# Shared expert computed from kept transposed rows beside the routing; routed results scattered tile by tile

## The diff under test

The shared expert is computed in another form. The normalized rows, transposed by chunk for the logits, are all kept (2048 columns); the up products have the weights as the stationary side and 512 tokens as columns, so that their result is already transposed for the down product. 16 such units (4 chunks x 4 slices of the inner width) are put between the logits, the prefix sums and the scatter; VectorE's multiplications and updates for them are put between its routing steps. Each row that is scattered carries its token's number in a 129th word. Each of the 23 routed tiles' results is scattered by GpSimd straight to its tokens' rows; after the last, four plain loads bring them back. Rows of the sorted list that no token fills carry a number beyond the last token; this list of empty rows (1.5 MB) is now written before the second attention instead of after the first one's statistics. Loops are written out. In two places the next queries' rows stand between the updates, not behind them.

```diff
+            def up(g):
+                c, f = g // FK, g % FK
+                pe.wait_ge(s_sg, past(g - 2))
+                pe.wait_ge(s_sm, past(g - 2))
+                xc = xcols[:, c * CW:(c + 1) * CW]
+                pe.matmul(bank[4 + g % 2][:], wmoe[:, NE, f * P:(f + 1) * P], xc, start=True, stop=True)
+                pe.matmul(bank[6 + g % 2][:], wmoe[:, NE, FF + f * P:FF + (f + 1) * P], xc, start=True, stop=True).then_inc(s_sh, 1)
             columns(0)
...
+            columns(1)
+            logits(0)
+            up(0)
+            columns(2)
+            logits(1)
+            up(1)
+            columns(3)
+            logits(2)
+            up(2)
+            logits(3)
+            up(3)
             pe.wait_ge(s_dve1, DVE1["onehot"])
             hot = rt[:, 2].rearrange("p b e -> p (b e)")
+            pe.matmul(bank[2][:, 0:P], C["before"], hot, start=True, stop=True)
+            pe.matmul(bank[2][:, P:2 * P], ones_sq[:], hot, start=True, stop=True).then_inc(s_pe1, 1)
+            for g in range(FK, NC * FK):
+                up(g)
+                if g % FK == 0:
+                    moe_shared_down_pe(pe, g // FK - 1)
+
+        def moe_shared_down_pe(pe, c):
+            pe.wait_ge(s_sm, past(FK * c + FK - 1))
+            pe.wait_ge(s_su, past(c - 1))
+            for k in range(CB):
+                for f in range(FK):
+                    mm = pe.matmul(bank[3][:, k * P:(k + 1) * P], shared_slot(FK * c + f)[:, k * P:(k + 1) * P],
+                                   wmoe[:, NE, 2 * FF + f * P:2 * FF + (f + 1) * P], start=f == 0, stop=f == FK - 1)
+            mm.then_inc(s_so, 1)
```

VectorE's routing, and the updates after the routed tiles:

```diff
+            dve.tensor_copy(rowx_token, C["token"].unsqueeze(2))
+            mul(0)
+            mul(1)
...
             dve.tensor_tensor(hot, eq, of_batch(rs[:, 0, :]), ALU.is_equal).then_inc(s_dve1, 1)
+            mul(2)
             dve.wait_ge(s_pe1, PE1["prefix"])
...
             dve.wait_ge(s_dve1, DVE1["prefix_read"])
+            mul(3)
...
             ch.step(dve.tensor_reduce(tiles, cm, AX.X, ALU.add))
+            mul(4)
+            update(0)
...
+            ch.step(dve.tensor_scalar(start, start, float(P), None, ALU.mult))
+            mul(5)
...
+            for g in range(6, NC * FK):
+                mul(g)
+                if g % FK == 0:
+                    update(g // FK - 1)
+            update(NC - 1)
...
+        def moe_update(dve, ch, c):
+            dve.wait_ge(s_yl[c], 16)
+            xc = x_sb[:, c * CB:(c + 1) * CB, :]
+            dve.tensor_tensor(xc, xc, ygath[:, c * CB:(c + 1) * CB, :], ALU.add).then_inc(s_xup, CB)
+            dve.wait_ge(s_xup, past(upd(ST_MOE, c * CB + CB - 1)))
+            dve_stats_of(dve, ch, range(c * CB, (c + 1) * CB))
```

TensorE's order of the routed tiles:

```diff
+            pe.wait_ge(s_sm, past(NC * FK - 1))
+            e = {n: expert(pe, n) for n in range(2)}
+            pe_tileT(pe, 0)
+            pe_tileT(pe, 1)
+            moe_shared_down_pe(pe, NC - 1)
+            pe_up(pe, 0, e[0])
+            pe.wait_ge(s_su, past(NC - 1))
+            for j in range(NX + 1):
+                if j + 1 < NX:
+                    pe_up(pe, j + 1, e[j + 1])
+                if j + 2 < NX:
+                    pe_tileT(pe, j + 2)
+                if j > 0:
+                    pe_down(pe, j - 1, e.pop(j - 1))
+                if j + 2 < NX:
+                    e[j + 2] = expert(pe, j + 2)
+                if j < NX:
+                    pe_gT(pe, j)
```

Loads, scatters, empty rows, and the order of queries and updates:

```diff
+        def moe_sp(sp):
+            sp.wait_ge(s_scat, 16 * B)
+            for n in range(NX):
+                sp.wait_ge(s_xtp, past(n - 2))
+                if n >= NR:
+                    sp.wait_ge(s_placed[n % 2], 16 * ((n - NR) // 2 + 1))
+                sp.dma_start(xr[:, n % NR, :], rows_dram[n]).then_inc(s_rl[n % 2], 16)
+                if n in (3, 5):
+                    sp_load(sp, 2, n // 4, 1)
+            for u in range(2):
+                sp.wait_ge(s_placed[u], 16 * ((NX + 1 - u) // 2))
             for c in range(NC):
+                sp.dma_start(ygath[:, c * CB:(c + 1) * CB, :],
+                             y_dram[c * CW:(c + 1) * CW].rearrange("(b t) d -> t b d", t=P)).then_inc(s_yl[c], 16)
             for c in range(2, NC):
                 sp_load(sp, 2, c, 1)
+
+        def empty_rows_pool(pool):
+
+            pool.wait_ge(s_lo, past(RMS_JOBS + K_JOBS - 1))
+            pool.wait_ge(s_vb[2], past(NC - 1))
+            for u in range(2):
+                pool.wait_ge(s_vst[u], past_dma((3 * NC - 1) // 4))
+            pool.memset(empty, 0.0).then_inc(s_empty, 1)
+            pool.wait_ge(s_empty, 1)
+            pool.tensor_copy(empty.bitcast(U32).rearrange("p (n w) -> p n w", w=RW)[:, :, P:RW],
+                             C["no_token"].unsqueeze(2)).then_inc(s_empty, 1)
+            pool.wait_ge(s_empty, 2)
+            pool.dma_start(rows_dram.rearrange("n t w -> t n w"), empty.rearrange("p (n w) -> p n w", w=RW)).then_inc(s_zero, 16)
...
+            for n in range(NX):
+                pool.wait_ge(s_yo, past(n))
+                pool.indirect_dma_start(y_dram, bass.IndirectOffsetOnAxis(ap=xr_token[:, n % NR, :], axis=0),
+                                        yo[:, n % 2, :], None).then_inc(s_placed[n % 2], 16)
...
-        def queries_dve(dve, l):
+        def queries_dve(dve, l, update):
             bias = colbias[:, 2 * l:2 * l + 1]
-            dve_rows(dve, ST_ATT[l], 0)
+            update(0)
             for c in range(NC):
                 if c + 1 < NC:
-                    dve_rows(dve, ST_ATT[l], c + 1)
-                dve_mid(dve, qjob(l, c), bias)
+                    update(c + 1)
+                dve_rows(dve, ST_ATT[l], c)
+                if c > 0:
+                    dve_mid(dve, qjob(l, c - 1), bias)
+            dve_mid(dve, qjob(l, NC - 1), bias)
```

More of the change, by code:

```diff
@@ L29 @@
 NX = B + NE - 1
-NT = B + NX
-T1 = B // 2
-T2 = T1 + NX
+RW = P + 1
+NR = 6
 EPS = 1e-5
@@ L275, in build_program @@
         pos = sb("pos", [P, B], U32)
-        pos_y = sb("pos_y", [P, B], U32)
-        xr = sb("xr", [P, 2, P])
+        xr = sb("xr", [P, NR, RW])
+        xr_token = xr[:].bitcast(U32)[:, :, P:RW]
+        empty = spare[:, 4 * B * P:4 * B * P + NX * RW]
+        rowx_words = k_own[:].rearrange("p u h b t -> p (u h b t)").bitcast(F32)[:, 0:B * RW]
+        rowx = rowx_words.rearrange("p (b w) -> p b w", w=RW)
+        rowx_token = rowx_words.bitcast(U32).rearrange("p (b w) -> p b w", w=RW)[:, :, P:RW]
         xs = sb("xs", [P, 2, P])
@@ L353, in build_program @@
         s_w5, s_w7, s_zero = sem("s_w5"), sem("s_w7"), sem("s_zero")
-        s_rows, s_scat = sem("s_rows"), sem("s_scat")
-        s_gath = [sem(f"s_gath{c}") for c in range(NC)]
+        s_scat = sem("s_scat")
+        s_placed = [sem("s_placed_even"), sem("s_placed_odd")]
+        s_yl = [sem(f"s_yl{c}") for c in range(NC)]
+        s_sh, s_sg, s_sm, s_so, s_su = (item(f"s_shared_{k}") for k in ("h", "g", "m", "o", "u"))
+        s_lgp, s_empty = sem("s_logits"), sem("s_empty")
         s_rl = [item("s_rl_even", 16), item("s_rl_odd", 16)]
@@ L1467, in twist_dve, with twist_update @@
                     dve.tensor_tensor(cols, cols, tws[:, u, :], ALU.add).then_inc(s_cyc, 1)
-            for c in range(NC):
-                dve_update_chunk(dve, ch, st, c, RP_CORR + 2 * NC + c)
+        def twist_update(dve, ch, c):
+            dve_update_chunk(dve, ch, ST_TWIST, c, RP_CORR + 2 * NC + c)
         def twist_pe(pe):
@@ L1592, in bitw_pe_transpose, with shared_slot, mul, update @@
             mm.then_inc(s_pe1, 1)
-        RP_MOE = RP_CORR + 3 * NC
+        def shared_slot(g):
+            return tbuf[:, g % 6] if g % 6 < 4 else tws[:, g % 6 - 4]
         def moe_route_dve(dve, ch):
             st = ST_MOE
+            def mul(g):
+                dve.wait_ge(s_sg, past(g))
+                dve.tensor_tensor(shared_slot(g), shared_slot(g), bank[6 + g % 2][:], ALU.mult).then_inc(s_sm, 1)
+            def update(c):
+                dve.wait_ge(s_so, past(c))
+                xc = flat(x_sb[:, c * CB:(c + 1) * CB, :])
+                dve.tensor_tensor(xc, xc, bank[3][:], ALU.add).then_inc(s_su, 1)
             for c in range(NC):
                 rstd_ready(dve, norm(st), c)
-                for k in range(CB):
-                    b = c * CB + k
-                    ins = dve.tensor_scalar(xall[:, b, :], x_sb[:, b, :], mv[:, b, 0:1], rstd[:, b:b + 1],
+                for b in range(c * CB, (c + 1) * CB):
+                    ins = dve.tensor_scalar(rowx[:, b, 0:P], x_sb[:, b, :], mv[:, b, 0:1], rstd[:, b:b + 1],
                                             ALU.subtract, ALU.mult)
                 ins.then_inc(s_xn, 1)
+            dve.tensor_copy(rowx_token, C["token"].unsqueeze(2))
+            mul(0)
+            mul(1)
             lg, eq, hot, tot, sa, sbb, cmp, tmp = (rt[:, k] for k in range(8))
[L1610 to L1614, removed]
+            dve.wait_ge(s_lgp, 1)
```

(108 more changed lines are left out.)

119 lines of the change are left out of this document (31 added, 88 removed).

## The computation

```python
def geglu(x, w1, w2, w3):
    return jax.nn.gelu(x @ w1, approximate=False) * (x @ w2) @ w3
xf = x.reshape(-1, C)                      # 2048 x 128, after a layer norm
shared = geglu(xf, w1s, w2s, w3s)          # w1s, w2s: 128 x 512, w3s: 512 x 128
logits = xf @ Wg                           # 8 experts
idx = jnp.argmax(logits, axis=-1)
final = jnp.zeros_like(xf)
for e in range(N_EXPERTS):
    y = geglu(xf, W1[e], W2[e], W3[e])
    final = final + jnp.where((idx == e)[:, None], y, 0.0)
return (shared + final).reshape(B, T, C)   # added to x
```

## Baseline

| | before |
|---|---|
| time, median of 3 | 714.99 us |
| the profiled execution: time / span | 715.15 us / 713.3 us |
| TensorE busy (matmul) | 576.8 us, 81% |
| VectorE busy | 444.6 us, 62% |
| ScalarE busy | 332.3 us, 47% |
| GpSimd busy | 128.6 us, 18% |
| chain that ended last | PE 57%, DVE 25%, issue 8%, ACT 6%, DMA 2% |
| mean granted TensorE clock | 0.839 of full speed |

### Its profile

How to read it: one execution, slowest core, us unless ns; L and a number is a source line. 1 busy time by engine, 2 the same in 40 slices (tenths; PEclk the granted TensorE clock), 3 DMA queues, 4 the chain that set the end, 5 groups by cost and what they waited for, 6 DMA issues and landing times.

```text
span 713.3 us, 15181 instructions
## 1 busy us (share of the span) xinstructions
PE 576.8 (81%) x5342; PEld 357.6 (50%) x5343; DVE 444.6 (62%) x1204; ACT 332.3 (47%) x583; POOL 128.6 (18%) x179
## 2 busy tenths in 40 slices
PE   4866999887888983699897399999995569996586
PEld 4853555576662222256566266565664236663133
DVE  5756699648482667378774444434446458996775
ACT  3654576544443540377662122222221247774787
POOL 3346011122020002200000260000036210222210
PEclk9996899969867995689986599999998679998555
DMA  5399820024495000773608610111137176000001
GB/s 164 94 271 269 165 58 3 2 85 142 92 226 144 1 0 0 126 135 80 115 27 262 206 63 16 37 37 37 37 75 106 42 136 116 28 3 1 0 16 45
DMA packets 51583, 61.70 MB, mean 86 GB/s; under 512 B 9552, under 2 KB 42576, under 8 KB 49216
## 3 DMA queue, kind: packets, MB, share of 16 engines
q1 hardware_dynamic: 47616, 50.56, 30.2%
q0 software_dynamic: 2944, 9.90, 6.0%
q10 hardware_dynamic: 960, 0.40, 0.2%
HBM read 39.92 MB, written 20.91 MB: 85 GB/s over the span
## 4 chain that ended last, share of the span: by engine, by line
PE 57%; DVE 25%; issue 8%; ACT 6%; DMA 2%; SPq 1%; POOLq 0%; POOL 0%; DVEq 0%; ACTq 0%
DVE negm L715 6%; PE score_ps L1704 5%; PE chain_ps L689 5%; PE chain_ps L1719 5%; PE prob_ps L1705 5%; PE score_ps L651 4%; PE prob_ps L671 3%; PE chain_ps L710 3%; PE prob_ps L1711 2%; PE prob_ps L676 2%; PE prob_ps L1489 2%; PE prob_ps L463 2%; DVE stats_all L777 2%; PE chain_ps L705 2%; PE prob_ps L661 2%
## 5 line engine op out<-in xcount | busy, mean ns | idle before, releaser
L715 DVE TENSOR_REDUCE negm<-score_ps 128x8 f32<-128x1024 f32 x96 | 117.4, 1223 | 35.3 <-PE score_ps L651 33.7
L803 ACT ACTIVATE probs<-prob_ps 128x1024 f32<-128x1024 f32 x96 | 95.2, 1024 | 5.6 <-PE prob_ps L676 4.6
L1792 DVE TENSOR_TENSOR tws<-tws,prob_ps 128x512 f32<-128x512 f32 x39 | 26.8, 687 | 81.2 <-ACT tws L1774 81.2
L1774 ACT ACTIVATE tws<-score_ps 128x512 f32<-128x512 f32 x39 | 23.3, 597 | 103.5 <-PE prob_ps L1705 103.5
L689 PE MATMUL chain_ps<-probs,v_in 128*18 128x128 f32 x1536 | 64.0, 286 | 4.5 <-issue 3.9
L1015 POOL TENSOR_TENSOR rstd<-vareps,neg_half 128x4 f32<-128x4 f32 x24 | 25.5, 1063 | 218.2 <-DVE vareps L772 218.2
L1704 PE MATMUL score_ps<-wmoe,xs 128*128 (+1 forms) x78 | 43.0, 635 | 6.5 <-issue 5.9
L797 ACT ACTIVATE maxrows<-prob_ps 128x512 bf16<-128x512 bf16 x48 | 28.7, 597 | 41.1 <-PE prob_ps L661 41.1
L1719 PEld LDWEIGHTS chain_ps<-wmoe,ymask 128*128 128x128 f32 x312 | 38.0, 191 | 14.8 <-issue 12.7
L689 PEld LDWEIGHTS chain_ps<-probs,v_in 128*18 128x18 f32 x1536 | 35.2, 100 | 19.7 <-issue 11.8
L1719 PE MATMUL chain_ps<-wmoe,ymask 128*128 (+1 forms) x312 | 42.5, 279 | 1.7 <-DVE ymask L1797 1.7
(11 more groups left out here) (339 smaller groups left out, 1252.7 us busy)
## 6 DMA issues: line engine op xcount, KB each, us to landing
qk_parts<-parts SPq DMA_DIRECT2D x48, 192.0 KB, 5.2
wmoe<-qk_parts SPq DMA_DIRECT2D x48, 128.0 KB, 5.4
wmoe<-in_L_ffn_W SPq DMA_DIRECT2D x24, 256.0 KB, 5.6
v_rows<-wmoe SPq DMA_DIRECT2D x12, 432.0 KB, 6.5
v_in<-v_rows SPq DMA_DIRECT2D x12, 432.0 KB, 4.9
wmoe<-qk_parts POOLq DMA_DIRECT2D x24, 128.0 KB, 9.8
k_own<-qk_parts SPq DMA_DIRECT2D x24, 128.0 KB, 6.2
xr<-rows_dram SPq DMA_DIRECT2D x39, 64.0 KB, 1.8
```

Source lines behind the costliest of these rows:

```text
L715: dve.tensor_reduce(negm[:, n % 2, pair, :], score_ps[:].rearrange("p f (h k) -> p (f h) k", h=GH), AX.X, ALU.max, negate=True).then_inc(s ...
L803: act.activation(probs[:, pair, :], prob_ps[pair][:].rearrange("p f n -> p (f n)"), ACT.Exp, scale=float(1 / np.sqrt(HD))).then_inc(s_exp, 1)
L1792: dve.tensor_tensor(gl[:, u, :], gl[:, u, :], bank[2 + u][:], ALU.mult).then_inc(s_g, 1)
```

## Forecast, written ahead of the run

The prediction took TensorE in the mixture-of-experts stage, once routing is over, to bound the kernel. Its terms, 17 + 4 + 4 - 1 = 24 us of gain, gave 691 us, range 680 to 704.

## Timing with the edit

Faster: a run takes 3.8% less time than it did.

| | before | after |
|---|---|---|
| median of 4 runs | 713.22 us (710.75 to 715.71) | 686.14 us (680.67 to 687.3) |
| ratio | | 0.9617, 95% interval 0.9553 to 0.9681 |
| the profiled execution: time / span | 715.15 / 713.3 us | 680.67 / 678.7 us |

The changed kernel is 3.8% (27 us) faster.

A forecast was written before the change was run, and what follows sets the result against it.

The forecast's parts named there:

- The start of the routed tiles: Mixture stage: scatter starts at about 416 us instead of 404.3, lasts until about 439 us; first routed products at about 446 us.
- The sum: The prediction's added-up gains: 17 us to the first update, 4 + 4 us in the queries, less 1 us: 24 us.
- A gain of 9 us: Mixture stage: without transposes the 16 shared units take 2.61 us each, 42 us in all instead of 51 us.
- 23 tiles at 3.2 to 3.3 us: Mixture stage: the routed tiles' pace after the change, from first routed products at about 446 us to 520 us.
- the sum's 17 us: Through the mixture stage: first update behind the routed tiles at about 530 us against 547.39 us.
- The end of the stage: Behind the routed tiles, from 520 us: 3 us to drain, 4 us last scatter, 3 us to read back.
- The queries, 4 + 4 - 1 us: Interleaved updates hide about 4 us here and 4 us after the twist stage; 1 us off for writing empty rows.
- The way to the other side: TensorE stays at half clock, shared part takes 84 instead of 42 us, about 725 us; slower by over 1%: 0.04.

## Review

### Why the prediction was right

Predicted were 691 us and a gain of 24 us; measured were 686.1 us and 27 us.

**The main cause.** The mixture stage, from the last update of the attention ahead of it to the first update behind the routed tiles, fell from 166.6 to 146.0 us. The largest single part comes from a side part of the change: with TensorE's 23 routed tiles written out and each expert number read once and ahead, and nothing else changed, the kernel before took 698.6 us instead of 715.1 us. Two routed tiles took 7.24 us in the loop and 6.32 us written out, and the 22 steps from the first routed tile to the last 69.5 instead of 79.6 us; in the whole change they took 68.1 us. With the queries' rows put between the updates as well, the kernel before took 691.2 us (0.9619 of the time before, against 0.9617 for the whole change). The shared expert in its new form beside the routing, together with the scatter by tile, made the mixture stage some 10 us shorter again: it took 153.7 and 155.7 us in two kernels without these parts, and 146.0 and 143.6 us in two with them. In the changed kernel the first routed tile starts 11.3 us later after the attention than before (64.6 against 53.2 us), and 20.4 us fewer stand behind the last one (13.4 against 33.7 us), since no shared tiles are left there. How much of these 10 us is left in total time isn't settled, since the two ratios are only known to 1.0% and 0.6% to each side.

**The start of the routed tiles: right.** The sum had the scatter begin 35 us after the attention (416 less 381) and the first routed product at 65 us. Measured were 34.0 and 64.6 us. The scatter began 23.5 us after the attention in the kernel before, so it is delayed by 10.5 us. With the shared part put behind the routing it began at 25.2 us: 8.8 us of the delay are the multiplications and updates between VectorE's steps, as the sum said. The scatter then ends last, and TensorE waits 3.2 us for its rows. Behind that wait stand 5.3 us of shared down products that don't need the rows and could have begun some 2 us earlier, in the wait; the sum didn't name them.

**"A gain of 9 us" for the shared units: the pace is right, and the gain isn't that of the overlap.** A unit was put at 2.61 us, and four took 10.46 us, 2.6 us each, against 3.16 us for a shared tile before; over 16 that is 8.7 us. No run changed the form alone. With the shared part put behind the routing in the changed kernel, the scatter began 9 us sooner, but the first routed product came at 65.9 instead of 64.6 us, and the mixture stage took 147.9 instead of 146.0 us (143.6 us in a second trace of the same mixture code). The overlap with routing gains 2 to 4 us: what it takes from TensorE's wait it adds to VectorE's routing.

**23 tiles at 3.2 to 3.3 us: nearly right for the changed kernel, but the step left out where the gain lay.** The sum followed the changed kernel's own clock and never set the pace of a routed tile after against that before. From the rows ahead of the prediction it took 3.16 us, a shared tile's step; the routed ones took 3.62 us. So the total came out right, and the text names transposes and an earlier start as the source of a gain whose largest part, 11.5 us (79.6 to 68.1), lies in these steps, 10.1 us of it in TensorE's loop and reads alone. The step was also put a little too long: 22 steps at 3.2 to 3.3 us are 71 us, and 68.1 us were measured, since a step takes 3.16 us and the first two tiles start only 1.7 us apart. These 3 us are nearly the whole error of the sum's 17 us, where the stage gave 20.6 us.

**The end of the stage: right.** From the last routed tile's first product to the first update the sum had 13 us (one step of 3.2 us, 3 to drain, 4 for the scatter, 3 to read back). Measured were 13.4 us: the scatter took 2.2 us and the read 2.8 us, and the rest more than was put. Without the scatter by tile, with the gathers at the end, this stretch took 24.2 us and the kernel 702.0 us.

**The queries, 4 + 4 - 1 us: near for the third attention, too high for the second.** The stretch before the third attention went from 45.3 to 41.8 us (means of three traces each), 3.5 us for the 4 us put. That before the second went from 48.1 us (mean of the kernel before and two variants with its order) to 42.5 us (mean of the changed kernel and three variants with its order), but together with the attention behind it only from 109.9 to 108.6 us, 1.3 us where 3 us were put. In three of these four traces TensorE waits 3.5 to 5.6 us for a load of values in the attention, in the fourth 4.8 us for a load of stacks ahead of it. The kernel before with TensorE's tiles written out and the rows between the updates has neither, and takes 101.7 us for both stretches. So the order is worth some 8 us where the loads come in time, and in the changed kernel late loads take most of that back. There the 1.5 MB of empty rows are written in this stretch, for which 1 us was taken off; that this makes the loads late is a guess from where it stands, and no run moved it.

**The way to the other side didn't come.** It had TensorE at half clock through all shared products. The granted clock rose to 1.00 by 388 us, some 13 us after the first shared product at 375 us, while the kernel before had it at 0.50 until 412 us.

**What the sum left out, and luck.** Up to the first update of the stage ahead of the second attention's queries the changed kernel and its variants are 3.4 us ahead (means of 265.5 and 268.9 us); the sum put nothing there, and no run shows a cause. The misses have either sign: 3.6 us too little in the mixture stage, 3.4 us too little there, 1.7 and 0.5 us too much in the queries. That they partly cancel, so that 24 us were forecast and 27 us came, is in part luck.

**What the two traces show beyond this isn't settled.** They differ by 4.5 us in the second attention (65.1 and 60.6 us), and one would like to credit the keys that the change no longer loads there. Moving these loads alone left the kernel at 717.4 us against 715.1 us. In nine traces this stage took 60 to 61 us five times and 65 to 69 us four times. Three of the four long ones are those of the changed kernel's variants that wait for values; the fourth is the kernel before, and its variant with the same loads, TensorE's tiles written out, took 60.5 us.

### What to carry to other kernels

When two sequences are compared, compare the pace of the part that the change seems to leave alone as well: a gap of half a microsecond at each turn of a loop, put down to "issue" and to no other engine, made 10 us over 23 steps here and went away when TensorE's loop was written out. Write out a loop whose steps read a register for their addresses, and read that register a step ahead. Work put beside a chain of small steps on another engine only pays if it doesn't lengthen that chain. A stage that gets shorter must be measured together with the one behind it, which may wait for the same loads, and a stretch that differs between two single traces should be looked at in a third before it is explained.

### What was not expected of the hardware

A TensorE loop of two tiles a turn costs nothing that can be seen when its addresses hang on the loop's counter alone (3.16 us a tile), and 0.46 us a tile when each tile also reads its expert number from on-chip memory (3.62 us). Written out, with the same late reads, it is 3.27 us a tile on average, and with early reads 3.16 us. The Trainium skill, "Advanced Engine Details and Errata", section "Control Flow Timing", gives 51 ns for a branch and 108 ns for a compare-and-branch. What goes here with the loop is 0.70 us a turn (7.24 less 6.54), of which one branch of either kind would be an estimated 7 or 15% by that page's figures; no run here takes the rest apart, and none has the loop with early reads.

A scatter of 128 rows of 512 bytes to device memory landed 2.23 us after its issue, and the plain load of 256 KB behind it took 2.78 us. Gathers of the same rows, in flight together, took 5.9 us in the median and 10.6 us at most.
